# Patch embedding: the bias goes into the accumulation as a bf16 matmul, and ScalarE copies the rows out

**Trace summary.** One profiled execution on the slowest core, in us unless ns is written; L12 is line 12 of the kernel. 1 busy time (PEld: TensorE's weight loads), 2 busy tenths in 40 slices (PEclk: granted clock), 3 DMA queues, 4 the chain that ended last, 5 costly groups with the idle time before them and its releaser, 6 DMA issues. The chain is left out here.

```text
span 2101.7 us, 43416 instructions
## 1 busy us (share of the span) xinstructions
PE 1932.1 (92%) x12970; PEld 1360.5 (65%) x12970; DVE 1498.8 (71%) x4359; ACT 779.4 (37%) x1782; POOL 1005.6 (48%) x677
## 2 busy tenths in 40 slices
PE   5777769999999999999999999999739989899997
PEld 2333335666666666666666666666528878788886
DVE  6888855677777777777777777877636777666664
ACT  3445433334343343433434334344313223233332
POOL 0000016666676666766676666766412232234343
PEclk6555559999999999999999999999859999999999
DMA  8999950001010000000100101000035554566662
GB/s 309 375 365 347 350 202 16 15 26 34 19 35 23 25 33 19 28 29 24 34 19 25 33 22 36 19 25 25 20 118 194 178 182 155 170 223 218 217 212 72
DMA packets 147914, 234.86 MB, mean 112 GB/s; under 512 B 35674, under 2 KB 116527, under 8 KB 147738
## 3 DMA queue, kind: packets, MB, share of 16 engines
q1 hardware_dynamic: 132618, 212.51, 29.9%
q0 software_dynamic: 13888, 20.76, 3.0%
q10 hardware_dynamic: 1360, 1.00, 0.2%
HBM read 189.17 MB, written 37.15 MB: 108 GB/s over the span
## 5 line engine op out<-in xcount | busy, mean ns | idle before, releaser
L962 POOL TENSOR_TENSOR att_swapped<-att_swapped,att_sin_t 128x784 f32<-128x784 f32 x192 | 356.0, 1854 | 454.4 <-ACT att_swapped L851 453.8
L967 POOL TENSOR_TENSOR att_rot<-att_rot,att_swapped 128x784 f32<-128x784 f32 x192 | 355.1, 1850 | 64.9 <-DVE att_rot L1012 52.1
L639 PE MATMUL pj<-att_x,att_wqk 128*128 128x392 f32 x768 | 294.0, 512 | 0.0
L1662 ACT ACTIVATE ffn_hid<-ffn_h,ffn_b 128x256 f32<-128x256 f32 x336 | 134.9, 474 | 346.0 <-PE ffn_h L1582 344.6
L1688 POOL DMA_INDIRECT out<-ffn_y,ffn_token x112 | 127.8, 1142 | 269.9 <-DVE ffn_y L1436 245.1
L1012 DVE TENSOR_TENSOR att_rot<-pj,att_cos_t 128x784 f32<-128x784 f32 x192 | 183.0, 965 | 100.7 <-ACT att_swapped L851 100.7
L851 ACT ACTIVATE att_swapped<-pj 128x784 f32<-128x784 f32 x192 | 157.6, 821 | 242.0 <-PE pj L639 122.6
L709 PEld LDWEIGHTS s_bank<-att_rot 64*128 64x128 f32 (+1 forms) x3072 | 206.6, 163 | 53.1 <-issue 10.6
L1595 PE MATMUL ffn_o<-ffn_w,ffn_hid 128*128 128x192 f32 x1344 | 231.1, 329 | 0.0
L399 PE MATMUL tok<-tok_patches,tok_mix 128*64 128x192 f32 x784 | 151.4, 540 | 79.6 <-DVE tok_mix L336 79.6
L973 POOL DMA_INDIRECT dispatched<-att_row,att_slot_i x128 | 122.7, 958 | 206.1 <-DVE att_slot_i L1153 171.8
(11 more groups left out here) (156 smaller groups left out, 3021.2 us busy)
## 6 DMA issues: line engine op xcount, KB each, us to landing
tok_patches<-in_patches SPq DMA_DIRECT2D x98, 768.0 KB, 6.5
ffn_w<-in_w SPq DMA_DIRECT2D x112, 576.0 KB, 4.7
att_x<-xT SPq DMA_DIRECT2D x32, 392.0 KB, 3.0
ffn_rows<-dispatched SPq DMA_DIRECT2D x56, 196.0 KB, 2.9
tok_brow<-bias_rows SPq DMA_DIRECT2D x196, 48.0 KB, 5.0
h_rows<-tok_hs SPq DMA_DIRECT2D x98, 96.0 KB, 6.1
att_hres<-h_rows SPq DMA_DIRECT2D x64, 147.0 KB
ffn_b<-in_b SPq DMA_DIRECT2D x56, 96.0 KB, 5.4
```

Of the source, the lines that this page charges most:

```text
L639: ins = pe.matmul(out(side), lhs(side, slice(0, 128), 1 - side, side), rhs(side, slice(0, 128), 1 - side, side), start=first, stop=not first)
L962: pool.tensor_tensor(swapped[:, n % 2], swapped[:, n % 2], sin_t[:, n % 2].unsqueeze(2).broadcast_to([128, 2, 2, N]), ALU.mult).then_inc(q ...
L967: pool.tensor_tensor(dst, dst, swapped[:, n % 2], ALU.add).then_inc(qk_rotated, 1)
L1662: act.activation(hid[:, s, m], h_out(m), ACT.Gelu, bias=b1[:, s, m:m + 1]).then_inc(h_active, 1)
```

**Old kernel.**

| what | value |
|---|---|
| time, median of 3 runs | 2101.91 us (2100.76 to 2103.43) |
| profiled execution, its span | 2103.55 us, 2101.7 us |
| busy over the span: PE, DVE, ACT, POOL | 92%, 71%, 37%, 48% |
| granted TensorE clock, 50 to 300 us | 0.50 of full speed (1.2 GHz) |
| `tok_patches` loads | 98 of 768 KB, 6.5 us to landing |
| `tok_brow` loads | 196 of 48 KB, 5.0 us to landing |
| `h_rows` stores | 98 of 96 KB, 6.1 us to landing |

**Task.**

```python
decoded = jnp.einsum('bcnp,nfp->bcnf', x_patched, decode_weights) + decode_biases[None, None, :, :]
h = jnp.einsum('bcnf,nc->bnf', decoded, merge_weights) + merge_biases[None, :, None]
# b = 64 images, c = 3 channels, n = 196 patches, p = 256 pixels, f = 192 features
# layernorm(h) goes to the attention
```

**Modification.** The bias is split on VectorE into three bf16 rows whose sum is the fp32 bias. For a pair of patches six rows of 192 are loaded in place of 128 rows, and one bf16 matmul with a 6 x 128 matrix of ones and zeros puts the bias into the bank before the fp32 products accumulate onto it. ScalarE copies the finished rows out of PSUM. Pair 3 is loaded before the wait for the written bias, and each bias load is issued beside its patches.

```diff
+PARTS = 3
+        "c_halves": np.repeat(np.repeat(np.eye(2, dtype=f), PARTS, axis=0), 64, axis=1),
-        brow = sb("brow", [128, RING, D])
+        brow = sb("brow", [2 * PARTS, RING, D], BF16)
             def load_bias(j, s):
-                for u in range(2):
-                    sp.dma_start(brow[u * B:(u + 1) * B, s],
-                                 bias_dram[bass.ds(j, 1), u].broadcast_to([B, D])).then_inc(brow_in[s], 16)
+                sp.dma_start(brow[:, s], bias_dram[bass.ds(j, 1)].rearrange("o k f -> (o k) f")).then_inc(brow_in[s], 16)
             load(2, 2)
+            load(3, 3)
             sp.wait_ge(bias_kept, 16)
             for s in range(RING):
-                if s >= 3:
+                load_bias(s, s)
+                if s >= 4:
                     load(s, s)
-                load_bias(s, s)
             def refill(r, s):
                 sp.wait_ge(multiplied, (r - 1) * RING + (s + 1))
                 load(r * RING + s, s)
+                load_bias(r * RING + s, s)
             # ScalarE
+            def copy_h(r, s):
+                act.wait_ge(multiplied, r * RING + (s + 1))
+                if later(r):
+                    act.wait_ge(h_out[s], r * 16)
+                act.activation(hs[:, s], banks[HB[s]][:, 0:D], ACT.Copy).then_inc(h_copied, 1)
             def step(r, s):
                 scale_first_channel(r, s)
+                if later(r) or s >= 2:
+                    copy_h(*before(r, s, 2))
             # VectorE
+            for k in range(PARTS):
+                part = dve.tensor_copy(parts[:, :, k], dbias[:])
+                if k < PARTS - 1:
+                    chain.link(part)
+                    chain.link(dve.tensor_tensor(dbias[:], dbias[:], parts[:, :, k], ALU.subtract))
+            part.then_inc(bias_made, 1)
-                dve.tensor_tensor(hs[:, s], banks[HB[s]][:, 0:D], brow[:, s], ALU.add).then_inc(h_copied, 1)
             # TensorE
             def product(r, s):
+                pe.wait_ge(brow_in[s], r * 16 + 16)
+                pe.matmul(banks[HB[s]][:, 0:D], halves_b[:], brow[:, s], start=True, stop=False, skip_group_check=True)
                 pe.wait_ge(mixed, r * RING + (s + 1))
-                                        wts[:, s, u, k], start=(k == 0), stop=(k == KC - 1))
+                                        wts[:, s, u, k], start=False, stop=(k == KC - 1), skip_group_check=True)
```

More of the change, by code:

```diff
@@ L179, in tokenize @@
         wts = patches[:, :, PIXELS:].rearrange("p s (u k f) -> p s u k f", u=2, k=KC)
-        brow = sb("brow", [128, RING, D])
+        brow = sb("brow", [2 * PARTS, RING, D], BF16)
+        halves = sb("halves", [2 * PARTS, 128])
+        halves_b = sb("halves_b", [2 * PARTS, 128], BF16)
         mix = sb("mix", [128, RING, 2, KC * B])
@@ L193, in tokenize @@
         mbias = sb("mbias", [HALF, 2])
+        parts = sb("parts", [HALF, 2, PARTS, D], BF16)
         msum = sb("msum", [HALF, 2])
@@ L235, in _ @@
             sp.dma_start(ident[:], a["c_ident"]).then_inc(const_in, 16)
+            sp.dma_start(halves[:], a["c_halves"]).then_inc(const_in, 16)
             load(1, 1)
             load(2, 2)
+            load(3, 3)
             sp.wait_ge(bias_kept, 16)
             for s in range(RING):
-                if s >= 3:
+                load_bias(s, s)
+                if s >= 4:
                     load(s, s)
-                load_bias(s, s)
             def refill(r, s):
@@ L251, in store_copied @@
                 store(r * RING + s, s)
-                if not isinstance(r, int) or r < ROUNDS - 1:
-                    load_bias(r * RING + (s + RING), s)
             for r in range(1, 3):
@@ L272, in _ @@
         def _(pool):
-            pool.wait_ge(bias_made, 2)
-            pool.dma_start(bias_dram.rearrange("i u f -> i (u f)"), dbias[:].rearrange("i u f -> i (u f)")).then_inc(bias_kept, 16)
+            pool.wait_ge(bias_made, 1)
+            pool.dma_start(bias_dram.rearrange("i k f -> i (k f)"), parts[:].rearrange("i u k f -> i (u k f)")).then_inc(bias_kept, 16)
         @block.scalar
         def _(act):
-            act.wait_ge(const_in, 32)
+            act.wait_ge(const_in, 48)
             act.wait_ge(setup, 1)
@@ L313, in _ @@
                     step(r, s)
+            for s in range(RING - 2, RING):
+                copy_h(ROUNDS - 1, s)
             for s in range(RING - 3, RING):
@@ L326, in _ @@
             for u in range(2):
-                dve.tensor_scalar(dbias[:, u], dbias[:, u], msum[:, u:u + 1], mbias[:, u:u + 1],
-                                  ALU.mult, ALU.add).then_inc(bias_made, 1)
-            dve.wait_ge(const_in, 32)
+                last = dve.tensor_scalar(dbias[:, u], dbias[:, u], msum[:, u:u + 1], mbias[:, u:u + 1],
+                                         ALU.mult, ALU.add)
+            chain.link(last)
+            for k in range(PARTS):
[4 more added lines that the diff above has]
+            part.then_inc(bias_made, 1)
+            dve.wait_ge(const_in, 48)
+            dve.tensor_copy(halves_b[:], halves[:]).then_inc(setup, 1)
             def merge_channels(r, s):
@@ L369, in step @@
                 if later(r) or s >= 2:
-                    add_bias(*before(r, s, 2))
                     count(*before(r, s, 2))
@@ L382, in _ @@
             for s in range(RING - 2, RING):
-                add_bias(ROUNDS - 1, s)
                 count(ROUNDS - 1, s)
@@ L389, in _ @@
         def _(pe):
-            pe.wait_ge(const_in, 32)
+            pe.wait_ge(const_in, 48)
+            pe.wait_ge(setup, 2)
             def product(r, s):
@@ L1760, in build @@
     h_dram = nc.dram_tensor("h_rows", (HALF, 2, B, D), F32, kind="Internal").ap()
-    bias_dram = nc.dram_tensor("bias_rows", (HALF, 2, D), F32, kind="Internal").ap()
+    bias_dram = nc.dram_tensor("bias_rows", (HALF, 2 * PARTS, D), BF16, kind="Internal").ap()
     z_dram = nc.dram_tensor("dispatched", (ZROWS, ROW), F32, kind="Internal").ap()
```

**Effect.** Run time went down by 1.5%.

The changed kernel takes 2070.44 us, median of 4 runs (2068.44 to 2072.77); the kernel before 2102.67 us beside it. The ratio is 0.9848, interval 0.9831 to 0.9866: 32 us less. The profiled execution took 2072.44 us, its span is 2069.9 us.

A forecast was written before the change was run, and what follows sets the result against it. VectorE was taken to bound the first stage at 2.80 us per pair; 2.52 us would save 26 us over some 93 pairs, the start losing 1 to 3: net 24 us, giving 2078 us, range 2063 to 2093.

The forecast's parts named there:

- The pace: First stage, time from one patch pair's mix to the next: 2.52 us expected, 0.28 us saved on some 93 pairs, 26 us.
- VectorE's slot: First stage, bias add on VectorE: 0.38 us per pair goes away, so VectorE alone would allow 2.42 us.
- the loop over two pairs: First stage, mix, product, transpose, copy to xT, scaling: comes back after about 4.8 us, a limit of 2.4 us per pair.
- The DMA engines: First stage, nearly always busy, share 0.99: with a tenth fewer bytes they need 2.5 us per pair at most.
- The bf16 matmul: First stage, added one-pass matmul on TensorE: 0.2 to 0.3 us, fitting into its remaining 0.63 us.
- the way to slower: First stage: bf16 matmul costs 0.8 us, not 0.25, TensorE needs 2.97 us per pair, time 2118 us; chance of slower 0.06.
- The start: Before the steady pairs: loses 1 to 3 us through later bias write and first product; loading pair 3 earlier returns part.
- Later stages stay: Stages after the first, including attention: claimed to stay as they were.

**Why the time fell, and what the prediction had right.**

**The main cause: two limits, lifted together.** VectorE set the pace of the embedding, and its own operations filled it. The change took the bias add off VectorE and nearly all bias bytes off the DMA engines (2.2 KB per pair in place of 96 KB) at the same time. The pace, the mean time from one pair's channel mix to the next, fell from 2.808 to 2.449 us. In the kernel before, with the bias reloads left out and the add kept on VectorE, it was 2.796 us; with the add taken off and the reloads kept, 2.639 us; with both, 2.466 us. So the add was the limit, and the DMA engines stood right behind it: without the smaller loads only half of the gain in pace would have come, as patch loads then landed after 11.1 us in place of 6.6 and ScalarE's scaling waited for them.

**VectorE's slot: right.** The prediction took the add's slot as 0.38 us per pair and VectorE alone as good for 2.42 us. An extra addition of the same size, put back into the changed kernel on VectorE, raised the pace to 2.647 us, and the time to 2086.18 us although the attention was 5.1 us shorter there. It brought back 0.20 of the 0.36 us, as nothing waited for its result: its slot was 0.26 us, against 0.38 for the add, on which the statistics behind it depended. The add cost VectorE its run time and a wait for its own result, and both went. The 2.42 us were close: the nearest pairs of the changed kernel stand 2.34 us apart, and 2.40 is the mean in a stretch where TensorE ran at its higher level.

**The pace: 2.52 us was forecast, 2.449 came.** The term was sized at 0.28 us per pair and measured 0.36. The prediction put a limit right behind VectorE, the loop over two pairs from mix through product, transpose and copy back to the scaling. A limit of that kind is there: in a stretch of the changed kernel with TensorE at 0.50 of its clock (144 to 171 us) the mix came back every 2.51 us, in one at 0.99 (72 to 86 us) every 2.40 us, so TensorE's speed counts in the pace; that it counts through just this loop is read from the timeline and was not tried. What the prediction left out is that TensorE does not stay at the lower level: its granted clock over 150 to 200 us was 0.60, against 0.50 before. Why it rises is open: with the extra addition on VectorE, TensorE was busy for 46.1 of the same 50 us and stayed at 0.50, while in the kernel before with the copy on ScalarE and no reloads it was busy for 32.5 of 37.5 us at 0.50 and rose behind them. The clock did not make the gain: at 0.50 it was still 0.30 of the 0.36 us.

**The DMA engines: right in kind.** The prediction took a DMA share of 0.99 as the sign of a limit close behind, at most 2.5 us per pair with a tenth fewer bytes. Where the DMA engines did set the pace, with all bytes and no add on VectorE, they took 2.67 us per pair; a tenth less of that is 2.40, an estimate, so 2.5 was on the safe side. The share itself said little: it was 0.99 before, 1.01 after, and 1.04 where the DMA engines did set the pace. The time from issue to landing of a patch load told them apart (6.6, 5.7 and 11.1 us over 50 to 210 us). The Trainium skill, "Perfetto Trace Analysis", section "Identifying the Most-Contended Engine", says that with 16 DMA engines occupancy misleads; the shares of 0.99, 1.01 and 1.04 agree.

**The bf16 matmul: right.** Its slot was 0.28 us, estimated at 0.2 to 0.3, and it cost nothing: without it, and without bias reloads, the pace was 2.466 us. So the way to slower, a matmul of 0.8 us that makes TensorE the limit, did not come about.

**The start: wrong side.** A loss of 1 to 3 us was forecast, from a longer way to the bias write and a first product that waits for the rows, with part given back by loading pair 3 earlier. The way did grow, the queue's wait for the write from 7.3 to 8.3 us, and the first product did wait, until 15.09 us. But pair 3's mix started at 17.90 us in place of 21.13. Before, two issues of spread bias rows, about 1.1 us together, stood between one patch load and the next, so that loads 3, 4 and 5 were issued at 15.50, 17.28 and 19.05 us. Now the queue issues a bias load in about a third of a microsecond. With pair 3's early load alone undone that load was issued at 13.54 us and its mix started at 18.42: the smaller bias loads gave most of the better start, not the early load. The early load even held the bias rows up, as the first of them was issued at 13.69 us with it and at 12.20 without it (11.67 in the kernel before).

**"Later stages stay": wrong by 5.1 us.** The attention, unchanged, took 1177.3 us from its first to its last gate operation, against 1172.2. The change shortened VectorE's program for the embedding and so moved the code of its attention loop, which was then, by the packets, loaded again in each turn (two passes): 90 instruction packets on one queue in place of 24, and six passes of 38.57 us in place of 37.72. Fourteen idle one-column memsets behind the embedding, which only move that code, brought the packets to 26, the attention to 1172.3 us and the time from 2070.44 to 2065.68 us. In all eight kernels profiled, 23 to 26 packets went with an attention of 1172.2 or 1172.3 us, and 90 or 91 with 1177.3 to 1194.5. The kernel before with the copy on ScalarE and all bias rows loaded shows how large this can be: in its profiled execution, 2111.28 us long, the embedding was some 14 us shorter and the attention 22.2 us longer; its median, 2105.57 us, is no better than before either.

**The sum.** From pair 3 to pair 97 the mixes took 264.6 us before and 230.5 after: 34.1 us, where 26 was forecast. The start gave 3.2 us, where 2 us of loss was forecast. Attention took back 5.1. That is 32.2 us; the medians differ by 32.2 us. The forecast of 24 us was too small by two terms, the pace (by 8) and the start (by 5), and too large by one, the attention (by 5). That the last two cancel is luck; the way the pace would fall was understood, its size was not.

**What to carry to other kernels.**

When one engine's own work fills a stage, look for the limit behind it before sizing the gain, and lift both: here either half alone gave nothing, or half of the gain in pace and none in time. Read the time from issue to landing to see whether DMA engines are full; their busy share stays near one in both cases. And when a change shortens an engine's program, look at later loops of that engine: if the instruction packets rise or an operation waits for "issue" once per turn, part of the gain may be lost to code loading, and moving the code can bring it back, as it did here (1177.3 to 1172.3 us in the attention).

**What the runs showed of the hardware.**

A loop can be loaded anew in each turn or not, depending on where its code lies. One queue had 24 instruction packets in the kernel before, 90 after the change, and 26 when 14 instructions were put in front of VectorE's attention loop. The cost differed too: 0.85 us in six of the passes in one kernel, 1.6 to 1.9 us in every second pass in another. Why it is hidden mostly in the one and not in the other wasn't tried. The Trainium skill, "Runtime: NRT & Kernel Launch", section "Instruction fetch mechanics", says that a taken branch to a page that the engine doesn't hold has to wait for a fetch; the packets and the waits for nothing but its own instructions agree with it (4.9 us in 7 waits in the changed kernel, 37.5 us in 13 in the one with the copy on ScalarE and all bias rows), and no run here shows the size of a page.

The granted clock of the profile can read 1.00 where TensorE ran at the lower level: in the run with the copy on ScalarE and the bias reloaded, the stretch from 150 to 200 us shows 1.00, while the product's matmuls took a median of 527 ns in the stretch from 50 to 200 us, as they did at 0.50 in the kernel before. Busy time of the stretch, and the product's durations (least, median, largest ns), in that run:

```profile
150.00:200.00 50.00, 40.83 (x190) 19.97 (x190) 39.91 (x152) 34.77 (x114) 0.00 (x0) 1.00 1.04 369
```

```profile
L401 PE MATMUL tok<-tok_patches,tok_mix x448: 527/527/583, 50.9 to 199.4; 128*64 128x192 f32 x150
```

The shortest that the changed kernel showed was 326 ns. The duration of one known matmul tells the level.
